# The last section's output rows are read back, summed on VectorE and stored by the SyncE queue instead of being added by GpSimd transfers

**Profiler page.** The page is one execution under the profiler, slowest core; times in us unless marked ns, Lnnn a source line. Parts: engine busy times, 40 slices in busy tenths (PEclk is TensorE's granted clock), DMA queues, the critical chain, the costliest instruction groups (busy, mean ns, idle before and its releaser), DMA issues. The chain is left out here.

```text
span 698.3 us, 15586 instructions
## 1 busy us (share of the span) xinstructions
PE 634.3 (91%) x5603; PEld 546.9 (78%) x5603; DVE 450.2 (64%) x1111; ACT 358.2 (51%) x1003; POOL 279.6 (40%) x276
## 2 busy tenths in 40 slices
PE   6879699999999999999889978999989999899995
PEld 5768597888989888888668845666658888888885
DVE  5568857577676757677766877777876633345431
ACT  3356444667475646667356734556552232355430
POOL 3066447433342434424320317533520277025562
PEclk9889989999999999999899989999997999999998
DMA  8210500000000000000004462333302011335321
GB/s 296 82 69 1 93 9 2 8 0 0 7 0 8 0 8 0 0 0 0 1 1 135 123 185 77 100 91 93 93 16 76 12 51 32 94 91 118 48 19 15
DMA packets 50585, 35.91 MB, mean 51 GB/s; under 512 B 4837, under 2 KB 45849, under 8 KB 50540
## 3 DMA queue, kind: packets, MB, share of 16 engines
q1 hardware_dynamic: 42812, 26.57, 13.9%
q0 software_dynamic: 7152, 7.51, 5.5%
q10 hardware_dynamic: 576, 1.25, 0.5%
HBM read 16.56 MB, written 6.38 MB: 33 GB/s over the span
## 5 line engine op out<-in xcount | busy, mean ns | idle before, releaser
L395 POOL TENSOR_TENSOR probs<-probs,rec 128x1024 f32<-128x1024 f32 x64 | 120.4, 1893 | 203.3 <-DVE rec L878 202.7
L481 ACT ACTIVATE probs<-psS,nmx 128x256 f32<-128x256 f32 x256 | 117.1, 483 | 68.4 <-DVE nmx L868 68.4
L868 DVE TENSOR_REDUCE nmx<-psS 128x4 f32<-128x1024 f32 x64 | 75.4, 1218 | 13.8 <-PE psS L636 13.7
L2366 DVE TENSOR_TENSOR m_a<-m_s,m_psU 128x256 f32<-128x256 f32 (+1 forms) x96 | 42.4, 443 | 62.0 <-ACT m_s L2194 61.8
L647 PE MATMUL psT<-ident,probs 128*128 128x128 f32 x512 | 72.9, 284 | 8.1 <-ACT probs L491 4.4
L2194 ACT ACTIVATE m_s<-m_psG 128x256 f32<-128x256 f32 (+1 forms) x96 | 38.4, 402 | 76.3 <-PE m_psU L2061 76.2
L636 PE MATMUL psS<-k,q 64*128 64x256 f32 x512 | 68.1, 408 | 2.8 <-ACT probs L481 2.8
L647 PEld LDWEIGHTS psT<-ident,probs 128*128 128x128 f32 x512 | 57.9, 145 | 15.6 <-ACT probs L491 7.2
L491 ACT COPY probs<-psT 128x512 f32<-128x512 f32 x64 | 38.7, 605 | 52.6 <-PE psT L647 52.6
L636 PEld LDWEIGHTS psS<-k,q 64*128 64x128 f32 x512 | 49.3, 197 | 13.0 <-issue 3.9
L2046 POOL DMA_INDIRECT out<-m_eo,m_token x24 | 36.7, 1529 | 52.3 <-ACT m_eo L2210 31.3
(11 more groups left out here) (302 smaller groups left out, 1634.6 us busy)
## 6 DMA issues: line engine op xcount, KB each, us to landing
s_kc<-k1T SPq DMA_DIRECT2D x16, 256.0 KB
s_k_blocks<-k1T SPq DMA_DIRECT2D x64, 48.0 KB
s_q_blocks<-wq POOLq DMA_DIRECT2D x64, 48.0 KB, 2.1
s_k_blocks<-zeros SPq DMA_DIRECT2D x1, 2048.0 KB, 10.0
sgu_raw<-in_L_ffn_rg SPq DMA_DIRECT2D x8, 256.0 KB, 3.3
sgu_raw<-in_L_ffn_ru SPq DMA_DIRECT2D x8, 256.0 KB, 3.9
rd<-in_L_ffn_rd SPq DMA_DIRECT2D x8, 256.0 KB, 4.3
gathered<-zeros SPq DMA_DIRECT2D x1, 1572.0 KB, 11.7
```

The lines of the kernel that those rows point to most:

```text
L395: pool.tensor_tensor(part, part, rec[:, unit % 2, :].rearrange("p (h k) -> p h k", k=1).to_broadcast([P, 4, 256]), ALU.mult).then_inc(prob ...
L481: last = act.activation(pr[:, slot, r, i, :], psS[:, unit, r, 256 * i:256 * i + 256], ACT.Exp, bias=nmx[:, unit, h:h + 1], accum_out=total ...
L868: dve.tensor_reduce(nmx[:, unit, :], psS[:, unit, :, :].rearrange("p r (i k) -> p (r i) k", i=2), AX_X, ALU.max, negate=True).then_inc(max ...
L2366: dve.tensor_tensor(dst, s[:, k % 2, 0:n], psU[:, k % 2, 0:n], ALU.mult).then_inc(a_ready, 1)
```

**Timings so far.**

| what | before |
|---|---|
| median of 3 runs | 701.37 us (698.64 to 702.79) |
| the profiled execution's own time | 700.09 us |
| its span | 698.3 us |
| mean granted TensorE clock | 0.955 |
| PE busy | 634.3 us (91%) |
| DVE busy | 450.2 us (64%) |
| ACT busy | 358.2 us (51%) |
| POOL busy | 279.6 us (40%) |

**Computes.**

```python
xg = xf[dispatch]                                   # 8 experts, 320 slots each
gate = jax.nn.silu(jnp.einsum('ech,ehi->eci', xg, rg))
up = jnp.einsum('ech,ehi->eci', xg, ru)
eout = jnp.einsum('eci,eih->ech', gate * up, rd)
contrib = eout * (w * valid)[..., None]
routed = jnp.zeros_like(xf).at[dispatch.reshape(-1)].add(contrib.reshape(-1, h))
shared = jax.nn.silu(x @ sg) * (x @ su) @ sd
return shared + SCALE * routed.reshape(b, s, h)     # the caller adds this to x
```

**Modification.** The two accumulating transfers of GpSimd are taken out, with their wait. SP, which had waited at the end only, now reads the LATE rows of `out` (256 KB) into `late_part` once all expert additions have landed. VectorE, in place of copying a PSUM result to `late_part`, waits for that read and adds the PSUM result onto it. SP then stores each half (128 KB) with a plain transfer.

```diff
@@ sync
                 sp.wait_ge(stored, 64)
                 sp.wait_ge(added, 16 * len(SLOT_TILES) * E)
+
+                sp.dma_start(late_part[:], out[LATE:B].rearrange("b s d -> s b d")).then_inc(late_loaded, 16)
+                for b in range(2):
+                    sp.wait_ge(late_ready, b + 1)
+                    t = LATE + 2 * b
+                    sp.dma_start(out[t:t + 2].rearrange("b s d -> s b d"), late_part[:, 2 * b:2 * b + 2, :]).then_inc(late_added, 16)
                 sp.wait_ge(late_added, 32)
@@ gpsimd
-                pool.wait_ge(added, 16 * len(SLOT_TILES) * E)
-                for b in range(2):
-                    pool.wait_ge(late_ready, b + 1)
-                    t = LATE + 2 * b
-                    pool.dma_start(out[t:t + 2].rearrange("b s d -> s b d"), late_part[:, 2 * b:2 * b + 2, :], accum_op=ALU.add).then_inc(late_added, 16)
@@ vector
                             if sec.last:
-                                dve.tensor_copy(late_part[:, 2 * b:2 * b + 2, :], result).then_inc(late_ready, 1)
+                                part = late_part[:, 2 * b:2 * b + 2, :]
+                                dve.wait_ge(late_loaded, 16)
+                                dve.tensor_tensor(part, part, result, ALU.add).then_inc(late_ready, 1)
```

More of the change, by code:

```diff
@@ L1944, in mixture @@
         shared_read, expert_read, late_ready, late_added = sem("m_shared_read"), sem("m_expert_read"), sem("m_late_ready"), sem("m_late_added")
+        late_loaded = sem("m_late_loaded")
         late_part = sb("m_late", [P, 4, D])
```

**Forecast.** TensorE was taken to bound the kernel until 691.39 us; 691.39 + 0.42 pass + 0.15 start + 2.3 landing + 2.8 closing = 697.1, 1.2 less than 698.3. Forecast 700.1 us in place of 701.37, range 697.8 to 702.0.

**Effect.** The kernel now needs 0.61% less time.

Over 14 runs of each, the changed kernel took 694.95 us (693.63 to 697.85) and the kernel before 698.89 us (696.53 to 702.79): a ratio of 0.9939, 95% interval 0.9918 to 0.9959. That is a gain of 0.61%, small but clear of the noise, or 4.3 us of 698.89 (2.9 to 5.7); the two medians lie 3.9 us apart. The forecast of 700.1 us rested on the first three runs of before, whose median lay 2.5 us above that of all 14; but its gain of 1.2 us was also 3.1 us too small, and it had given a gain of over 0.5% a chance of 0.10 only.

The account below looks back on a forecast made before the run.

Parts of the forecast that it names:

- its gain of 1.2 us: At the kernel's end, the new tail would end the span at 697.1 us in place of 698.3, under 0.2%.
- some 2.8 us of closing follow: After the last transfer lands at about 695.5 us, 2.8 us pass until the span ends at 698.3.
- The sum of pass, start of transfer, landing and closing: New end of the span: 691.39 + 0.42 + 0.15 + 2.3 + 2.8 = 697.1 us.
- GpSimd was idle but for these transfers: At the kernel's end, GpSimd did nothing besides the accumulating transfers, so freeing it gives nothing more.
- The plain store was sized too long: SP's last store was given 2.3 us to land, taken from a plain SP store of twice the size.
- the forecast tail of 5.7 us: From 691.39 us to the new end at 697.1: VectorE's add 0.42, store start 0.15, landing 2.3, closing 2.8.
- a plain store beats an accumulating one: At the kernel's end, a plain SP store lands in 2.3 us, against 3.4 for the accumulating transfer.
- The read back is free: Reading the 256 KB takes about 4.0 us, until near 689.0; only the first half waits, 1.2 us, off the path.
- The way to a slower time: Slow last additions and read, landing at say 694, delay VectorE's second add: 702.8 us; slower by over 0.5% given 0.07.

**Why the prediction was wrong: the closing was no constant.**

**The main cause.** At the close of the program each engine executes an instruction named DRAIN and then meets the others, so the program cannot close until GpSimd's DRAIN is over. In the program's last block that came 4.7 to 4.8 us behind the end of GpSimd's last instruction, in six kernels in which that instruction differed. With GpSimd's accumulating transfer last, its instruction ended at 693.32 us and its DRAIN at 698.1, of a span of 698.3. With the stores given to SP, GpSimd's last instruction ended at 681.82, its DRAIN at 686.5, and the close waited for SP's store alone, 692.2 us of a span of 692.6. The tail, from the start of VectorE's last pass to the end of the span, fell from 6.9 to 2.6 us, and the time by 0.61% (0.41 to 0.82). Giving GpSimd one memset of 0.20 us behind that pass, with the stores still SP's, brought the tail back up to 5.6 us and the time to 0.9996 (0.9975 to 1.0018) of the time before, against 0.9939 (0.9918 to 0.9959) without it; one transfer of 512 bytes brought the tail to 6.6.

**The step that failed** was the last term of the sum, "some 2.8 us of closing follow", taken as a constant of the program and carried over into the new end. It was the remainder of GpSimd's DRAIN behind the landing of its transfer, and 0.2 us of meeting: 695.7 to 698.3 us, 2.6 by that transfer's own landing of 3.6 us, 2.8 by the median of 3.4 that the prediction used. After the change the same stretch, last landing to end, is 0.4 us. This term alone is 2.4 us too large. It also had the wrong origin: the end of before didn't hang on the landing at all. The sum of pass, start of transfer, landing and closing had to add up to the span, as the closing was what was left of it. With that step fell the sentence that GpSimd was idle but for these transfers, so that freeing it gives nothing more: freeing it early is what took its DRAIN off the end. The chain of waits of the kernel before pointed there (start us, us, what):

```profile
688.83 1.27 POOL out L2054
690.10 1.99 issue
692.09 1.23 POOLq L1980
```

It ends in GpSimd's own queue at the closing line, not in SP's wait for the transfer. Its last piece stops at 693.32 us, 5.0 short of the end, so it is a hint only; what fills those microseconds is the DRAIN's own record, 692.1 to 698.1.

**The plain store was sized too long**, at 2.3 us from a store of twice the bytes; 128 KB by SP landed in 1.8. That is another 0.5 us. With 0.4 for the closing as well, the forecast tail of 5.7 us becomes 2.8, and 2.6 was measured; SP's store started 0.03 us behind the pass, not 0.15.

**That a plain store beats an accumulating one was true but worth little by itself.** The same plain stores issued by GpSimd landed in 2.3 us against 3.4 and gave 0.9993 (0.9972 to 1.0015) of the time before: with DRAIN behind them, only the shorter instruction counted (0.77 us against 1.21). Without GpSimd's DRAIN the kernel before would have met at SP's DRAIN, near 696.1 us (an estimate: 695.9 and the 0.2 us seen after); so, by the same estimate, of the 4.3 us about 2.2 are DRAIN's excess over the accumulating transfer's landing, and 2.1 are the faster issue and landing that SP's store brings once DRAIN is out of the way. The Trainium skill, DMA: Bandwidth & Descriptors, "Specifications", has the first byte of a GpSimd transfer at about 1 us and that of an SP transfer at about 0.6 us; here the same 128 KB landed in 2.3 us from GpSimd and in 1.8 from SP, a difference of 0.5 us between whole transfers where the page's first bytes differ by 0.4, which agrees.

**The read back is free, as forecast,** and even the first half waited for nothing: the rows were expected 1.2 us behind its result, but the last expert addition let the read start 2.65 us behind its own start (3.2 forecast), and the read took 2.9 us, not 4.0. VectorE's add took 0.42 us, as the copy did. The way to a slower time, the read landing behind the last result, had 4 us to spare: landed at 685.9, needed at 689.97.

**What to carry to other kernels.**

Where a kernel's time ends in transfers, look at the DRAIN of every engine on the closing line, and not only at the last landing: here what GpSimd did last set an end of its own some 4.7 us later. Read that lag in the trace of the kernel at hand, since it was not the same at the close of every block (next section). Let GpSimd finish at least that long before the last store lands, and give the last store to SP, even if it takes an extra read of rows that had to be accumulated, as long as the read fits under work that runs anyhow. A stretch between the last landing and the end that seems fixed may be a wait for somebody, as it was here: name it before it goes into a sum. The whole was worth 0.61% of this kernel.

**What the runs showed of the hardware.**

At the close of the program's last block GpSimd's DRAIN ended 4.7 to 4.8 us behind its last instruction in all six kernels, for an accumulating, a plain, a tiny and an indirect transfer and for a memset alike, while on the same line VectorE's took 0.45 to 0.46 us, ScalarE's 0.41, TensorE's 2.20 and SP's 0.01. GpSimd's began beside the last instruction or before it: in the changed kernel it is recorded from 677.5 us, 2.9 us before the last transfer. The program has two more blocks ahead of that one, and there the lag differs. Of the kernel before, GpSimd's last row and its DRAIN at the close of the first block, then of the second:

```profile
355.20 1.89 POOL L395 TENSOR_TENSOR probs<-probs,rec 128x1024 f32<-128x1024 f32 x1 [1.01 <-DVE rec L878]
L1006 POOLq DRAIN  x1: 2542/2542/2542, 355.3 to 355.3; - x1
...
510.35 0.88 POOL L1354 TENSOR_TENSOR x<-x,bo_bc 128x128 f32<-128x128 f32 x2
L1316 POOLq DRAIN  x1: 8966/8966/8966, 507.6 to 507.6; - x1
```

The first ends 0.7 us behind GpSimd's last instruction (357.8 against 357.09), the second 5.3 us (516.6 against 511.23); the other five traces have the same two lags. The last instruction is an addition or multiplication of tensors in both. What sets the blocks apart is what went before: in the first GpSimd had issued 8 transfers, the last of them at 9.80 us; in the second 64, the last of them some 1 us before that end; in the third 56 and more. So the 4.7 us do not belong to just any GpSimd instruction: that many or recent transfers lengthen the DRAIN of their block, even 12 us after the last one as with the memset, fits all three blocks, and no run here leaves the transfers out to show it. What in GpSimd takes those microseconds stays open too.

An accumulating transfer of 128 KB from GpSimd landed in 3.3 to 3.6 us, and its instruction kept GpSimd for 1.2 to 1.3 us; the same bytes without accumulation took 2.3 and 0.8 us.
